# New orders and PSUM slots for all engines, and one subtraction in four pieces, in a one-core transformer block

**Profiler page.** One profiled execution on the slowest core, in us unless ns is written; L12 is line 12 of the kernel. 1 busy time (PEld: TensorE's weight loads), 2 busy tenths in 40 slices (PEclk: granted clock), 3 DMA queues, 4 the chain that ended last, 5 costly groups with the idle time before them and its releaser, 6 DMA issues.

```text
span 1918.8 us, 46271 instructions
## 1 busy us (share of the span) xinstructions
PE 1840.0 (96%) x18248; PEld 1290.2 (67%) x18248; DVE 1264.4 (66%) x2669; ACT 1136.3 (59%) x2003; POOL 945.6 (49%) x990
## 2 busy tenths in 40 slices
...
GB/s 218 221 182 146 138 62 46 132 106 111 67 146 97 105 90 105 111 120 102 78 144 100 111 78 118 115 100 95 116 116 107 110 67 146 104 74 61 116 111 72
DMA packets 351959, 213.15 MB, mean 111 GB/s; under 512 B 284160, under 2 KB 285440, under 8 KB 350720
## 3 DMA queue, kind: packets, MB, share of 16 engines
...
## 4 chain that ended last, share of the span: by engine, by line
PE 80%; DVE 5%; issue 4%; DMA 4%; ACT 4%; POOL 1%; SPq 1%; POOLq 0%; ACTq 0%; DVEq 0%
PE ps L1000 30%; PE ps L1025 16%; PE ps L936 5%; PE ps L947 5%; PE ps L926 5%; PE ps L958 5%; PE ps L992 4%; PE ps L837 3%; PE ps L961 3%; DMA qT<-tok 2%; PE ps L895 2%; DVE mx L1491 1%; PE ps L905 1%; PE ps L825 1%; ACT p_hi L1176 1%
## 5 line engine op out<-in xcount | busy, mean ns | idle before, releaser
L1176 ACT ACTIVATE p_hi<-ps,exp_scale 128x512 f16<-128x512 f32 x512 | 341.3, 689 | 216.3 <-PE ps L947 209.3
L1602 POOL TENSOR_TENSOR p_lo<-p,p_hi 128x512 f16<-128x512 f32 x256 | 297.5, 1162 | 319.0 <-ACT p L1182 207.0
L1491 DVE TENSOR_REDUCE mx<-ps 128x1 f32<-128x512 f32 x512 | 332.9, 684 | 109.8 <-PE ps L936 107.2
L1000 PE MATMUL ps<-x2T,gate_w 128*128 128x256 f16 x3072 | 377.4, 273 | 1.6 <-DVE room L1539 1.2
L1000 PE MATMUL ps<-x2T,up_w 128*128 128x256 f16 x3072 | 377.3, 273 | 0.0
L1025 PE MATMUL ps<-room 128*128 128x512 f16 x1536 | 367.2, 379 | 0.3 <-DMA room<-down_mid 0.3
L1000 PEld LDWEIGHTS ps<-x2T,gate_w 128*128 128x128 f16 x3072 | 298.5, 98 | 56.1 <-DVE room L1539 4.9
L1000 PEld LDWEIGHTS ps<-x2T,up_w 128*128 128x128 f16 x3072 | 299.7, 98 | 49.0 <-issue 1.5
L1506 DVE TENSOR_TENSOR p_lo<-ps,p_hi 128x512 f16<-128x512 f32 x256 | 174.8, 687 | 171.4 <-ACT ps L1187 146.0
L1630 POOL TENSOR_TENSOR room<-room 128x256 f16<-128x256 f32 x256 | 173.7, 684 | 196.4 <-ACT room L1212 196.3
L1025 PEld LDWEIGHTS ps<-room 128*128 128x128 f16 x1536 | 148.9, 97 | 155.9 <-issue 1.8
...
## 6 DMA issues: line engine op xcount, KB each, us to landing
room<-down_mid SPq DMA_DIRECT2D x256, 256.0 KB, 3.0
...
```

Of the source, the lines that this page charges most:

```text
L1000: mm = nc.tensor.matmul(ffn_ps[i % 2][:, half * HALF:(half + 1) * HALF], weights[:, chunks[j // 4], kt, pw, j % 4 * P:(j % 4 + 1) * P], x2 ...
L1176: nc.scalar.activation(hi_buf(b, U)[:, 2 * j:2 * j + 2, :].rearrange("p h q -> p (h q)"), work[k], ACT.Exp, scale=exp_scale[:, 0:1]).then_ ...
L1491: nc.vector.tensor_reduce(mx[:, t, h:h + 1], work[k], AX.X, ALU.max).then_inc(sm_freed.sem, 1)
L1602: nc.gpsimd.tensor_tensor(lo, p32[:], hi, ALU.subtract).then_inc(p_low.sem, 1)
```

**Old kernel.**

| | before |
|---|---|
| time, median of 3 runs | 1916.78 us (1913.87 to 1917.79) |
| the profiled execution's own time | 1920.64 us |
| its span | 1918.8 us, 46271 instructions |
| TensorE busy | 1840.0 us (96%) |
| VectorE busy | 1264.4 us (66%) |
| ScalarE busy | 1136.3 us (59%) |
| GpSimd busy | 945.6 us (49%) |
| chain that ended last, by engine | PE 80%, DVE 5%, issue 4%, DMA 4%, ACT 4%, POOL 1%, SPq 1% |

**Reference program.**

```python
x = x + _layernorm(attn(_layernorm(x)))          # (8, 512, 512)
x = x + _layernorm(ffn(_layernorm(x)))
# attn
c_kv = x @ W_dkv + b_dkv;  v = (c_kv @ W_uv + b_uv)
c_q = x @ W_dq + b_dq;     q_rot = rotary(c_q @ W_qr + b_qr)
k_rot = rotary(x @ W_kr + b_kr)
attn = softmax(q_rot k_rot^T / sqrt(32));  out = (attn v) @ W_o + b_o
# ffn
x = fwht(x * SU_ug) / 64
x_up, x_gate = x @ W_up.T * (Wscale_ug[:2048] * 64), x @ W_gate.T * (Wscale_ug[2048:] * 64)
x = fwht(silu(x_gate) * x_up * SU_dp) / 64
out = x @ W_down.T * (Wscale_dp * 64)
```

**Modification.** The step lists of all five engines are new in FRONT, ORDER and BACK, and steps of attention move between PSUM slots. The steps, their operands and their sizes stay, but for one: GpSimd's subtraction for a weight chunk is four instructions of 512 columns in place of one of 2048, and the semaphore is raised after the last. FRONT and ORDER also end a few steps later in the pipeline, and ORDER and BACK begin so much later. Of the lists only a part is shown.

```diff
 ORDER = dict(
     PE="""
-        up.2@-1 proj.2.1 gate.3@-1 up.3@-1 smax.1.14 smax.1.15 down.0@-1 st.12 down.1@-1 st.13 gate.4@-1 up.4@-1
-        gate.5@-1 st.14 st.15 down.2@-1 av.1.0 av.1.1 st.16 st.17 st.18 up.5@-1 gate.6@-1 st.19 st.20 up.6@-1
...
+        st.13 gate.4@-1 st.14 up.4@-1 st.15 down.1@-1 av.1.0 gate.5@-1 down.2@-1 st.16 st.17 av.1.1 st.18
+        up.5@-1 gate.6@-1 st.19 st.20 up.6@-1 down.3@-1 st.21 gate.7@-1 smax.2.0 smax.2.1 up.7@-1 smax.2.2
...
-MIDDLE = {('proj', 0, 0), ('proj', 1, 1), ('proj', 2, 0), ('proj', 3, 1), ('smax', 0, 11), ('smax', 0, 13),
...
+MIDDLE = {('proj', 0, 0), ('proj', 1, 1), ('proj', 2, 0), ('proj', 3, 1), ('smax', 0, 7), ('smax', 0, 10),
...
 UPPER = {('o', 0), ('o', 2), ('proj', 1, 0), ('proj', 2, 1), ('proj', 3, 0), ('smax', 0, 1), ('smax', 0, 3),
-         ('smax', 0, 5), ('smax', 0, 7), ('smax', 0, 9), ('smax', 1, 2), ('smax', 1, 6), ('smax', 1, 8),
...
+         ('smax', 0, 5), ('smax', 0, 9), ('smax', 0, 11), ('smax', 1, 2), ('smax', 1, 6), ('smax', 1, 8),
...
 FRONT = dict(
     PE="""
-        aturn.0 aturn.1 aback.0 bos warm.7 warm.7 aback.1 c.1 c.0 proj.0.0 proj.0.1 warm.7 warm.7 proj.1.0
-        warm.3 warm.3 warm.3 warm.5 warm.4 v.0 warm.10 smax.0.0 smax.0.1 smax.0.2 smax.0.3 smax.0.4 smax.0.5
...
+        aturn.0 aback.0 aturn.1 warm.7 bos aback.1 c.1 warm.7 c.0 proj.0.0 proj.0.1 warm.7 warm.7 warm.3
+        proj.1.0 warm.3 v.0 warm.3 warm.5 warm.4 warm.10 smax.0.0 smax.0.1 smax.0.2 smax.0.3 smax.0.4 smax.0.5
...
     DVE="""
-        xs.0 init xs.1 xn.0 xn.1 xs.2 amx.4 xs.3 amx.3 amx.1 amx.2 amx.0 amx.5 xn.2 xn.3 abias adiag.0 asc
-        adiag.1 mx.0 mx.1 asd hads c.1 arow mx.2 mx.3 dmx proj.0.0 c.0 xs.0@1 brow proj.0.1 dsc proj.1.0 xn.0@1
-        mx.4 v.0 xs.1@1 smax.0.0 smax.0.1 smax.0.2 smax.0.3 smax.0.4 smax.0.5 smax.0.6 smax.0.7 smax.0.8
...
+        xs.0 xs.1 init xs.2 xn.0 xn.1 xn.2 xs.3 amx.4 amx.3 amx.1 amx.2 amx.0 amx.5 xn.3 abias adiag.0 asc mx.0
+        adiag.1 mx.1 asd c.1 mx.2 arow hads mx.3 dmx proj.0.0 c.0 xs.0@1 brow proj.0.1 dsc proj.1.0 mx.4
+        smax.0.0 smax.0.1 smax.0.2 smax.0.3 smax.0.4 v.0 smax.0.5 smax.0.6 smax.0.7 smax.0.8 smax.0.9 smax.0.10
...
     SP="""
-        xl.0 xl.1 lda.4 lda.2 lda.3 xl.2 lda.1 xl.3 lda.5 lda.0 ln1.0 ln1.1 ldx.0 ldx.1 ln1.2 ln1.3 ldx.2 ldx.3
-        ldv.2 ldv.0 ldv.3 ldv.4 ldv.1 raw.0 wput.0 xl.0@1 xl.1@1 wget.0 raw.1 ldx.4 stk.0.0 stk.0.1 raw.2 raw.3
...
+        xl.0 xl.1 lda.4 lda.2 lda.3 xl.2 xl.3 lda.1 lda.5 lda.0 ln1.0 ln1.1 ldv.2 ldv.0 ldx.0 ldx.1 ln1.2 ln1.3
+        ldx.2 ldx.3 ldv.3 ldv.4 ldv.1 raw.0 ldx.4 wput.0 xl.0@1 wget.0 raw.1 stk.0.0 xl.1@1 stk.0.1 raw.2 raw.3
...
             def cut_(b, k):
                 pool.wait_ge(cut_hi, k + 1)
-                nc.gpsimd.tensor_tensor(cut[k][:, 1, :], raw[k], cut[k][:, 0, :], ALU.subtract).then_inc(cut_lo, 1)
+                for j in range(4):
+                    cols = slice(j * 512, (j + 1) * 512)
+                    ins = nc.gpsimd.tensor_tensor(cut[k][:, 1, cols], raw[k][:, cols], cut[k][:, 0, cols], ALU.subtract)
+                ins.then_inc(cut_lo, 1)
```

More of the change, by code:

```diff
@@ new lines @@
+        smax.2.10 gate.9@-1 st.22 st.23 proj.3.0 av.2.0 st.24 st.25 av.2.1 up.9@-1 smax.2.11 down.6@-1 smax.2.12
+        smax.2.13 down.7@-1 smax.2.14 gate.10@-1 smax.2.15 st.26 st.27 down.8@-1 st.28 up.10@-1 st.29 gate.11@-1
+        up.11@-1 st.30 st.31 proj.3.1 down.9@-1 av.3.0 st.32 st.33 gate.12@-1 up.12@-1 st.34 gate.13@-1 av.3.1
+        st.35 up.13@-1 down.10@-1 st.36 down.11@-1 st.37 st.38 gate.14@-1 up.14@-1 st.39 smax.3.0 av.4.0
+        smax.3.1 smax.3.2 smax.3.3 down.12@-1 gate.15@-1 smax.3.4 smax.3.5 c.1@1 smax.3.6 st.40 up.15@-1 av.4.1
@@ new lines @@
+        st.41 c.0@1 proj.0.0@1 smax.3.7 smax.3.8 gate.16@-1 up.16@-1 st.42 smax.3.9 smax.3.10 down.13@-1
+        smax.3.11 down.14@-1 smax.3.12 smax.3.13 gate.17@-1 smax.3.14 st.43 smax.3.15 up.17@-1 st.44 st.45
+        proj.0.1@1 down.15@-1 gate.18@-1 st.46 st.47 up.18@-1 av.5.0 gate.19@-1 st.48 st.49 av.5.1 st.50
+        up.19@-1 proj.1.0@1 gate.20@-1 up.20@-1 smax.0.0@1 smax.0.1@1 down.16@-1 smax.0.2@1 down.17@-1
+        smax.0.3@1 st.51 smax.0.4@1 down.18@-1 down.19@-1 st.52 st.53 smax.0.5@1 gate.21@-1 st.54 up.21@-1 st.55
@@ new lines @@
+        st.56 av.6.0 gate.22@-1 smax.0.6@1 av.6.1 st.57 up.22@-1 gate.23@-1 smax.0.7@1 down.20@-1 smax.0.8@1
+        up.23@-1 smax.0.9@1 smax.0.10@1 down.21@-1 st.58 smax.0.11@1 gate.24@-1 st.59 st.60 up.24@-1 gate.25@-1
+        st.61 st.62 up.25@-1 down.22@-1 st.63 proj.1.1@1 av.7.0 smax.0.12@1 gate.26@-1 smax.0.13@1 smax.0.14@1
+        up.26@-1 smax.0.15@1 down.23@-1 av.7.1 v.0@1 v.1@1 v.2@1 gate.27@-1 down.24@-1 v.3@1 up.27@-1 down.25@-1
+        st.0@1 st.1@1 gate.28@-1 up.28@-1 st.2@1 st.3@1 gate.29@-1 o.0 st.4@1 up.29@-1 smax.1.0@1 down.26@-1
@@ new lines @@
+        exp.25 exq.12 xn.1@1 norm.1 exr.12 tk.3.0 hid.8@-1 tanh.9@-1 exp.26 exp.27 exq.13 exp.28 hid.9@-1 exr.13
+        exr.14 tanh.10@-1 exp.29 exq.14 xn.2@1 exp.30 exp.31 exr.15 norm.2 exq.15 tanh.11@-1 exp.32 hid.10@-1
+        exp.33 exr.16 hid.11@-1 tk.3.1 exq.16 xn.3@1 tanh.12@-1 exp.34 exp.35 exq.17 exr.17 yl.1@-1 tanh.13@-1
+        hid.12@-1 exp.36 exr.18 exp.37 exq.18 exp.38 exr.19 exp.39 exq.19 yn.3@-1 norm.3 tanh.14@-1 c.1@1 exp.40
+        hid.13@-1 hid.14@-1 exr.20 c.0@1 tanh.15@-1 exp.41 exq.20 norm.4 exp.42 exr.21 tk.0.0@1 tanh.16@-1
@@ new lines @@
+        hid.15@-1 exp.43 exq.21 exp.44 exp.45 exq.22 exr.22 tanh.17@-1 exp.46 exp.47 exq.23 exr.23 tk.0.1@1
+        exp.48 exp.49 exq.24 hid.16@-1 hid.17@-1 exp.50 tanh.18@-1 exr.24 exr.25 fe.0@-1 tanh.19@-1 fe.1@-1
+        hid.18@-1 norm.5 hid.19@-1 tanh.20@-1 exp.51 tk.1.0@1 exq.25 exp.52 exr.26 exp.53 exq.26 exp.54
+        hid.20@-1 exp.55 exq.27 exr.27 exp.56 tanh.21@-1 exr.28 exp.57 exq.28 hid.21@-1 tanh.22@-1 tanh.23@-1
+        exp.58 exr.29 hid.22@-1 hid.23@-1 exp.59 exq.29 tanh.24@-1 exp.60 norm.6 exr.30 exp.61 exq.30 exp.62
@@ new lines @@
+        tanh.25@-1 exp.63 exq.31 hid.24@-1 exr.31 hid.25@-1 v.0@1 v.1@1 v.2@1 tanh.26@-1 v.3@1 tanh.27@-1
+        tk.1.1@1 hid.26@-1 norm.7 fo.0@-1 exp.0@1 exp.1@1 exq.0@1 exr.0@1 exp.2@1 exp.3@1 exr.1@1 hid.27@-1
+        tanh.28@-1 exq.1@1 exp.4@1 exr.2@1 tanh.29@-1 oe.0 exp.5@1 hid.28@-1 exq.2@1 oe.1 exp.6@1 hid.29@-1
+        tanh.30@-1 yn.0 exr.3@1 exp.7@1 exq.3@1 oe.2 tanh.31@-1 yn.1 hid.30@-1 hid.31@-1 tk.2.0@1 oe.3 exp.8@1
+        exp.9@1 exq.4@1 exr.4@1 yl.2@-1 yl.3@-1 tanh.0 tanh.1 fe.2@-1 exp.10@1 hid.0 hid.1 exr.5@1 fe.3@-1
@@ new lines @@
+        low.12 smax.2.13 smax.2.14 gelu.9@-1 smax.2.15 xs.3@1 mtok.2 low.13 low.14 xn.2@1 norm.2 proj.3.1
+        gelu.10@-1 gelu.11@-1 low.15 yn.3@-1 xn.3@1 low.16 gelu.12@-1 low.17 norm.3 low.18 smax.3.0 low.19
+        gelu.13@-1 smax.3.1 smax.3.2 smax.3.3 smax.3.4 gelu.14@-1 smax.3.5 smax.3.6 c.1@1 low.20 norm.4 c.0@1
+        smax.3.7 smax.3.8 proj.0.0@1 gelu.15@-1 smax.3.9 smax.3.10 low.21 smax.3.11 smax.3.12 smax.3.13
+        smax.3.14 smax.3.15 gelu.16@-1 mtok.3 proj.0.1@1 gelu.17@-1 fs.0@-1 low.22 fs.1@-1 low.23 fe.0@-1
@@ new lines @@
+        fe.1@-1 norm.5 gelu.18@-1 proj.1.0@1 low.24 low.25 smax.0.0@1 gelu.19@-1 smax.0.1@1 smax.0.2@1
+        smax.0.3@1 smax.0.4@1 smax.0.5@1 gelu.20@-1 low.26 low.27 gelu.21@-1 low.28 smax.0.6@1 norm.6 smax.0.7@1
+        gelu.22@-1 smax.0.8@1 smax.0.9@1 smax.0.10@1 smax.0.11@1 gelu.23@-1 low.29 low.30 gelu.24@-1 gelu.25@-1
+        proj.1.1@1 smax.0.12@1 smax.0.13@1 low.31 smax.0.14@1 smax.0.15@1 mtok.0@1 v.0@1 norm.7 v.1@1 gelu.26@-1
+        v.2@1 v.3@1 gelu.27@-1 low.0@1 low.1@1 gelu.28@-1 o.0 low.2@1 oe.0 smax.1.0@1 gelu.29@-1 smax.1.1@1 ys.0
@@ new lines @@
+        hid.13@-1 hid.14@-1 norm.3 norm.4 proj.0.0@1 tok.0.0@1 hid.15@-1 low.20 low.21 low.22 proj.0.1@1 low.23
+        fs.0@-1 fs.1@-1 tok.0.1@1 hid.16@-1 low.24 hid.17@-1 fe.0@-1 proj.1.0@1 fe.1@-1 hid.18@-1 hid.19@-1
+        low.25 low.26 low.27 norm.5 tok.1.0@1 hid.20@-1 low.28 hid.21@-1 hid.22@-1 hid.23@-1 low.29 low.30
+        low.31 proj.1.1@1 hid.24@-1 norm.6 hid.25@-1 tok.1.1@1 norm.7 hid.26@-1 low.0@1 hid.27@-1 low.1@1 o.0
+        oe.0 o.1 ys.0 oe.1 hid.28@-1 hid.29@-1 low.2@1 yn.0 ys.1 o.2 yn.1 hid.30@-1 low.3@1 oe.2 hid.31@-1 o.3
@@ new lines @@
+        proj.2.1 st.12 st.13 dz.4 st.14 st.15 dy.9 av.1.0 st.16 st.17 dz.5 dy.10 proj.3.0 av.1.1 dy.11 st.18
+        st.19 st.20 dz.6 dz.7 st.21 dy.12 st.22 st.23 smax.2.0 dy.13 smax.2.1 av.2.0 st.24 dy.14 smax.2.2
+        smax.2.3 dz.8 av.2.1 st.25 st.26 smax.2.4 dy.15 st.27 st.28 dz.9 smax.2.5 dz.10 st.29 smax.2.6 smax.2.7
+        dz.11 smax.2.8 smax.2.9 ut.0 smax.2.10 smax.2.11 smax.2.12 smax.2.13 ut.1 smax.2.14 smax.2.15 proj.3.1
+        st.30 c.1@1 dz.12 ut.2 st.31 av.3.0 st.32 dz.13 st.33 av.3.1 st.34 dz.14 st.35 st.36 ut.3 dz.15 st.37
@@ new lines @@
+        c.0@1 ut.4 proj.0.0@1 smax.3.0 uh.0 smax.3.1 smax.3.2 smax.3.3 ut.5 smax.3.4 smax.3.5 st.38 ut.6
```

(101 more changed lines are left out.)

308 lines of the change are left out of this document (81 added, 227 removed), and 7 rows, old and new, of the table MIDDLE.

**Outcome.** Run time went down by 0.8%.

The changed kernel takes 1900.07 us (median of 4 runs, 1899.83 to 1902.97) against 1916.19 us (4 runs, 1913.87 to 1917.79): a ratio of 0.992, 95% interval 0.9903 to 0.9937, that is 16.1 us less. The profiled execution has a span of 1898.5 us.

The account below looks back on a forecast made before the run. The prediction took TensorE to bound the kernel once the weights are there. Its terms summed as 1916.8 - 5 + 1 = 1912.8 us, with 1 us more from the rest of the front: 1911.8 us, between 1901 and 1924.

Parts of the forecast that it names:

- The start: First 96 us: a load issued earlier cuts SyncE's queue time 3 to 5 us, VectorE's order some 1 us: -5 us.
- The four pieces: GpSimd's weight-chunk subtraction: four pieces cost 0.58 us more a chunk, 7 us over 12 chunks, 1 us of it on the path.
- The loop: 1,400 us of loop: at most 1.47 us in 200 to win, about 10 us; no change expected, give or take 5 us.
- the rest of the front's 1: Front beyond the start, reordered in the same way: may give 1 us more.
- The last batch: After the loop: no change expected in the sum with the loop, give or take 5 us, as TensorE's work is the same.

**Why the prediction was wrong.**

It forecast 1911.8 us, between 1901 and 1924; it is 1900.07 us. The direction was right, the size was not: the range did not reach low enough.

**The start: the size right, the cause only in part.** It was said that the first transposing transfer of the stack would spend 3 to 5 us less in SyncE's queue because one load of 1 MB is issued earlier, with 5 us in all for the start. The transfer took 6.17 in place of 11.30 us, and 7.01 with that load alone moved in the kernel before. Traces with the new front come to the first gate step of batch 0, the front's end, at 332.7 us in the mean (three traces, 331.9 to 333.2) against 338.2 (seven, 335.0 to 341.2): 5.5 us. But the sum counted on TensorE's idle time, and only 2.1 of these 5.5 us are idle time. The other 3.4 us are TensorE's busy time: as many matmuls took less, as the clock stood at the lower of its two levels (1.2 GHz) for 17.1 us up to there in each of the three traces, against 20.5 to 30.7 us in the seven. The prediction had no term for the clock, so that its 5 us came out is luck in part. Over whole runs the mean granted clock was 0.994 with the new front alone (ten runs) and 0.992 before (nineteen); which steps of the front raise it was not tested. The move of the load alone made the kernel 0.1% faster, 2 us. The new front alone before the old loop brought 1.7 us by the medians, within what can't be told from none; about 2 us of its lead went in the first old loop.

**The four pieces: nothing.** 1 us was put on the path. With one subtraction of 2048 columns in place of four, and all else of the change kept, the kernel took 1899.95 us, the same as with the pieces, though they take 4.64 us in place of 4.07. The Trainium skill ("SBUF — State Buffer", section "SBUF: two separate sides") says that GpSimd and some of VectorE's instructions share a pair of SBUF ports, which the one that starts first holds for its whole instruction. By that rule shorter instructions would let VectorE in sooner; no run here shows that it mattered.

**The loop: the step that failed.** It was said that the loop could win at most 1.47 us in 200, about 10 us, and then nothing was put down for it, because TensorE's work stays the same. The change won all of that: TensorE is busy for 200.00 of 200 us, a loop takes 208.4 us against 210.3, and with the lists of the loop and the last batch new, the front and the slots as before, the kernel took 1907.41 us against 1917.47 on the same chip (ratio 0.9946, 0.9929 to 0.9962). That is 10.1 of the 16.1 us: the main cause of the result is that TensorE no longer waits in the loop. In the two traces the six loops differ by 11.3 us, 8.3 of idle time and 3.0 of busy time at the same clock, so idle time was not quite the upper bound that it was taken for. TensorE's work is a floor; that it is unchanged says nothing of the idle time above it, and this idle time was what could be won. A term with a bound of 10 us on one side should not have been entered as zero, and the range had to reach down to the start's 5, the rest of the front's 1 and the loop's 10 together: 1916.8 - 16 = 1900.8, below the 1901 us at which it ended.

**What the loop's idle time was.** Nearly half of it is one transfer. The maxima of the scores of head group 1 go out by a transposing transfer that SyncE issues, and the next scores of TensorE, and ScalarE's next copy of tokens, wait for it. Before, SyncE issued three loads of 256 KB right ahead of it; the issue of the transfer then took 4.57 us in batch 3, and 2.80 in the changed kernel. Putting just this transfer ahead of the three loads, with VectorE's statistics of two input tiles moved to later places since they need two of those loads, made the kernel before 4.7 us faster (ratio 0.9972, 0.9959 to 0.9985); the statistics moved without the transfer gave nothing (1.0 us slower, ratio 1.001, 1.0 to 1.002). The other moves that looked nearest in the list of waits met this transfer too. TensorE's largest wait stood where it weights the values by the low halves of the probabilities right behind the high ones; with that late part moved away the kernel became 11 us slower (1927.48 us), of whose waits 5.3 us were for this transfer and as much for the maxima that free PSUM slots. With TensorE's, ScalarE's and VectorE's steps moved together but the transfer left in place it was 2.8 us slower by the medians, not to be told from none (ratio 1.0008, 0.9995 to 1.0021).

**The last batch: right.** No change was put down for it. From the first gate step of batch 6 to the end of the span the two traces differ by 1 us: 1918.8 - 341.2 - 1261.8 = 315.8 before, 1898.5 - 333.2 - 1250.5 = 314.8 after.

**Open.** The other half of the loop's gain wasn't taken apart. By step times a part of it lies in 0.5 us a loop behind the last two steps of the network's up product and in some 0.1 us at each place where the two parts of the weighting stand side by side; no run tested either. One engine's new list with the others' old ones was not run, so what each engine's list gives stays open. So does what raised the clock in the front.
